# Four partial tables of sums become two in an edge-attention kernel

## What was changed

`ACC` goes from 4 to 2. Tile k of a group adds to table k % 2 and waits on the semaphore of the add two back in place of the one four back; the semaphores themselves stay one for each k, so that the waits on a whole group's adds, which protect the buffers, are as before. The zero fills become 10 and the loads of a `collect` batch two. `collect` makes one addition for each batch in place of three.

```diff
--- before.py
+++ after.py
@@ -50,7 +50,7 @@
 CHUNKS = P // H
 CT = NT // CHUNKS
 LINE = CT * P
-ACC = 4
+ACC = 2
 AROWS = NP + P
 ZC = 10
 BIG = float(2 ** 100)
@@ -1090,9 +1090,9 @@
                     pool.wait_ge(s_idx, g + 1)
                     pool.sem_inc(s_turn, 1)
                     for k in range(G):
-                        wait_count(pool, s_sent[k], 16 * g)
+                        wait_count(pool, s_sent[(k + ACC) % G], 16 * (g + k // ACC))
                         pool.sem_inc(s_added, 1)
-                        pool.indirect_dma_start(c.acc_dram[k][:, :], bass.IndirectOffsetOnAxis(ap=idx[:, r, k:k + 1], axis=0),
+                        pool.indirect_dma_start(c.acc_dram[k % ACC][:, :], bass.IndirectOffsetOnAxis(ap=idx[:, r, k:k + 1], axis=0),
                                                 rows[:, r, k, 0:F], None, compute_op=ALU.add).then_inc(s_sent[k], 16)
                 each_group(pool, scatter)
                 for k in range(G):
@@ -1263,14 +1263,13 @@
     with ExitStack() as t:
         sb = lambda n, s, d: t.enter_context(nc.sbuf_tensor(n, s, d))
         cin = sb("co_rows", [P, 2, ACC, BW, F], F32)
-        part = sb("co_parts", [P, 2, 2, BW * F], F32)
         tot = sb("co_totals", [P, 2, BW * F], F32)
         ps = [t.enter_context(nc.psum_tensor(f"ps_co{b}", [P, 512], F32)) for b in range(2)]
         with nc.Block() as block:
             @block.sync
             def _(sp):
                 def load(g, b):
-                    wait_count(sp, s_add, 3 * (g - 1))
+                    wait_count(sp, s_add, g - 1)
                     for n in range(ACC):
                         sp.dma_start(cin[:, b, n, 0:batch_size(g), :],
                                      batch_rows(c.acc_dram[n], g)).then_inc(s_in[b], 16)
@@ -1283,16 +1282,13 @@
                     rows = lambda n: cin[:, b, n].rearrange("p w f -> p (w f)")[:, 0:m]
                     dve.wait_ge(s_in[b], ACC * batch_count(g, b))
                     wait_count(dve, s_tr, g - 1)
-                    for n in range(2):
-                        dve.tensor_tensor(part[:, b, n, 0:m], rows(2 * n), rows(2 * n + 1), ALU.add).then_inc(s_add, 1)
-                    dve.wait_ge(s_add, 3 * g + 2)
-                    dve.tensor_tensor(tot[:, b, 0:m], part[:, b, 0, 0:m], part[:, b, 1, 0:m], ALU.add).then_inc(s_add, 1)
+                    dve.tensor_tensor(tot[:, b, 0:m], rows(0), rows(1), ALU.add).then_inc(s_add, 1)
                 each_batch(dve, add)
 
             @block.tensor
             def _(pe):
                 def turn(g, b):
-                    pe.wait_ge(s_add, 3 * g + 3)
+                    pe.wait_ge(s_add, g + 1)
                     wait_count(pe, s_out, g - 1)
                     for k in range(batch_size(g)):
                         ins = pe.transpose(ps[b][:, k * P:(k + 1) * P], tot[:, b, k * F:(k + 1) * F], c.ident[:, :])
```

## The program it belongs to

```python
ex = jnp.exp(scores - seg_max[src])
seg_sum = jax.ops.segment_sum(ex, src, num_segments=N)
weights = ex / seg_sum[src]
weighted = v[src] * weights[:, :, None]
out = jax.ops.segment_sum(weighted, dest, num_segments=N)
out = out.reshape(N, F)
return out @ Wo.T + bo
```

## Where the time went without the edit

| | |
|---|---|
| median of 3 runs | 6024.91 us (6021.35 to 6027.73) |
| profiled execution: time, span | 6024.16 us, 6022.4 us |
| zero fills of the tables issued | from 144.46 us, 20 DMAs of 640 KB |
| indirect adds of `weigh` | 832, first starts at 2778.9 us, last at 4316.9 us |
| GpSimd busy in 3400 to 3800 us | 334.13 of 400 us |
| `collect` | first load issued at 4332.0 us, last addition starts at 4387.6 us |
| DMA share and rate in 4332 to 4389 us | 0.79, 225 GB/s |

### Profiler output for the unedited kernel

One profiled execution on the slowest core, in us unless ns is written; L12 is line 12 of the kernel. 1 busy time (PEld: TensorE's weight loads), 2 busy tenths in 40 slices (PEclk: granted clock), 3 DMA queues, 4 the chain that ended last, 5 costly groups with the idle time before them and its releaser, 6 DMA issues. The chain is left out here.

```text
span 6022.4 us, 83104 instructions
## 1 busy us (share of the span) xinstructions
PE 2947.0 (49%) x21843; PEld 2590.9 (43%) x21844; DVE 2392.6 (40%) x6222; ACT 761.3 (13%) x1621; POOL 3863.7 (64%) x4105
## 2 busy tenths in 40 slices
PE   6444444432232222214656566666364666666666
PEld 4333333322222222214556555555243666656564
DVE  6555555542232222366333333333234333333334
ACT  0111111100000000001111111111021222222122
POOL 0688888885666666624888888888503655566561
PEclk9755556555666656657887778777656888888788
DMA  2200000003222222202433443433431222222222
GB/s 89 89 12 11 11 11 11 11 10 106 63 70 66 68 66 65 66 21 19 36 35 35 36 35 35 36 35 35 79 89 49 62 60 61 62 61 62 60 63 59
DMA packets 310857, 293.26 MB, mean 49 GB/s; under 512 B 61667, under 2 KB 251552, under 8 KB 309791
## 3 DMA queue, kind: packets, MB, share of 16 engines
q0 software_dynamic: 198144, 170.19, 18.2%
q1 hardware_dynamic: 109790, 109.45, 6.2%
q10 hardware_dynamic: 2880, 13.11, 0.5%
HBM read 198.61 MB, written 93.92 MB: 49 GB/s over the span
## 5 line engine op out<-in xcount | busy, mean ns | idle before, releaser
L1095 POOL DMA_INDIRECT sums_dram<-we_merged_rows,we_idx x832 | 1286.1, 1546 | 420.4 <-issue 194.9
L1727 POOL DMA_INDIRECT ed_bg<-b_rows_dram,ed_idx x832 | 801.4, 963 | 537.8 <-issue 289.8
L802 POOL DMA_INDIRECT sc_k<-k_rows_dram,sc_idx x832 | 796.5, 957 | 429.8 <-issue 244.4
L657 POOL DMA_INDIRECT records_dram<-rec_out,row_idx x784 | 774.8, 988 | 206.6 <-issue 112.5
L888 PE MATMUL ps_q<-tab,sc_oht 128*128 x1664 | 312.0, 365 | 787.4 <-DVE sc_oht L817 534.7
L888 PEld LDWEIGHTS ps_q<-tab,sc_oht 128*128 128x128 f32 x1664 | 292.8, 274 | 805.3 <-issue 804.7
L1246 PE MATMUL ps_merged<-we_rows,we_same_dst 128*128 128x129 f32 x1664 | 334.9, 364 | 587.8 <-issue 443.0
L1761 DVE TENSOR_TENSOR vals<-vals,ps_ed_s 128x128 f32 x832 | 239.1, 287 | 821.7 <-PE ps_ed_s L1858 398.1
L1246 PEld LDWEIGHTS ps_merged<-we_rows,we_same_dst 128*128 128x128 f32 x1664 | 285.9, 259 | 623.5 <-issue 612.4
L1148 DVE SCALAR_TENSOR_TENSOR we_firsts<-we_merged_rows,lane_unmark,two_marks 128x4 f32<-128x4 f32 x208 | 46.3, 222 | 1014.2 <-ACT we_merged_rows L1191 1014.2
L832 DVE TENSOR_TENSOR sc_prods<-ps_q,sc_k 128x1024 f32<-128x1024 f32 x104 | 127.2, 1223 | 804.5 <-remote 715.2
(11 more groups left out here) (282 smaller groups left out, 6187.0 us busy)
## 6 DMA issues: line engine op xcount, KB each, us to landing
sc_lane_rows<-lanes_dram SPq DMA_DIRECT2D x104, 256.0 KB
ed_lane_rows<-lanes_dram SPq DMA_DIRECT2D x104, 256.0 KB
sc_k<-k_rows_dram,sc_idx POOLq DMA_INDIRECT x832
sums_dram<-we_merged_rows,we_idx POOLq DMA_INDIRECT x832
ed_bg<-b_rows_dram,ed_idx POOLq DMA_INDIRECT x832
sums_dram<-zero_rows ACTq DMA_DIRECT2D x20, 640.0 KB, 10.1
records_dram<-rec_out,row_idx POOLq DMA_INDIRECT x784
co_rows<-sums_dram SPq DMA_DIRECT2D x48, 256.0 KB, 4.0
```

Source lines behind the costliest of these rows:

```text
L657: pool.indirect_dma_start(c.rec_rows, bass.IndirectOffsetOnAxis(ap=idx[:, b, j:j + 1], axis=0), out[:, b, j, :], None, bounds_check=SLOTS ...
L802: pool.indirect_dma_start(kg[:, r, k * F:(k + 1) * F], None, c.k_dram[:, :], bass.IndirectOffsetOnAxis(ap=idx[:, r, k:k + 1], axis=0)).the ...
L1095: pool.indirect_dma_start(c.acc_dram[k][:, :], bass.IndirectOffsetOnAxis(ap=idx[:, r, k:k + 1], axis=0), rows[:, r, k, 0:F], None, compute ...
L1727: pool.indirect_dma_start(bg[:, r, k * F:(k + 1) * F], None, c.b_dram[:, :], bass.IndirectOffsetOnAxis(ap=idx[:, r, k:k + 1], axis=0)).the ...
```

## On the chip

The edit cost 2.4% of the run time.

The kernel after takes 6170.6 us (8 runs, 6166.5 to 6177.3) against 6026.9 us before (8 runs, 6016.6 to 6028.5): a ratio of 1.0242, with a 95% interval of 1.0231 to 1.0253. It is 2.4% slower, where 0.5% faster was forecast, and outside the range.

What follows compares the result with a forecast made beforehand. Weighing was taken as bound by GpSimd's adds and collecting by its loads; 6024.9 - 25 (collecting) - 8 (zero fills) + 4 (late landings) gave about 5996 us, range 5985 to 6022 us.

Steps and rivals of the forecast that it cites:

- What decides is whether landing fits between two issues: Weighing: landing plus start, 2.06 us, fits the 2.15 us after the add two back, so the 3.70 us cadence holds.
- Landing takes at most 1.90 us: Weighing: an add lands at most 1.90 us after its issue ends, read from a ScalarE copy waiting for an add.
- GpSimd starts a DMA within 0.16 us of a wait: Weighing: after a wait for a result GpSimd starts its DMA within 0.16 us, making 2.06 us with landing.
- The wait's 0.30 us gap as the worst case: Weighing: 0.30 us follows a 1.95 us landing, two adds take 3.80 us, kernel about 6040 us; slower by over 0.2%: 0.13.
- Half the loads of collecting save 25 us: Collecting: half the bytes and one addition cut a batch from about 4.4 to 2.3 us, 25 us less.
- Half the zero fills save 8 us: Start of placing: ten fills free ScalarE's queue sooner, its first copy starts at about 160.2, 8 us less.
- priced at 4 us: Weighing: 4 us allowed for late landings under the nearer wait, since half the slack that hid them is gone.

## Review

### Why the prediction was wrong

**The main cause.** The kernel was forecast 0.5% faster and became 2.4% slower, because each indirect add had to wait for the one two back, and GpSimd needs 0.82 us on average from passing such a wait to starting the add. The add two back lands, and the wait is passed, 1.77 us after its issue ends; then come 0.82 us, and 1.55 us of issue. Two adds take 4.14 us where they took 3.70, and 416 such pairs are the 181 us by which weighing grew (1539.5 to 1720.6 us). With four tables kept and this wait alone put in, the kernel took 6212.6 us against 6022.8; with the wait three back it took 6025.3 us, the time of before.

**What decides is whether landing fits between two issues: right.** The prediction gave an add 0.30 + 1.55 + 0.30 = 2.15 us from the end of issue of the one two back, and asked whether landing and start fit into it. That was the right question. The need was 1.77 + 0.82 = 2.59 us, 0.44 us too long, and 0.44 x 416 = 183 us.

**Landing takes at most 1.90 us: right.** Landing is the time from the end of an add's issue until a wait for it is passed. The bound was read from ScalarE's copy, which waits for the same adds. The mean is 1.77 us with two tables, and 1.79 with four tables and the same wait. With a quarter of the bytes in each add (on another chip) it fell to 1.54 us, and the period of two adds from 4.14 to 3.92 us, so it is a term of the chain. The Trainium skill, in "DMA: Bandwidth & Descriptors" (Anatomy of one DMA), puts about 2.0 us of fixed time on a DMA from GpSimd and most of it on the receipt of the write. The trace agrees in kind: three quarters of the bytes taken away saved 0.23 of 1.77 us.

**GpSimd starts a DMA within 0.16 us of a wait: the step that failed.** The row read for it is a DMA of the placing stage that starts 0.16 us after a copy on GpSimd itself, "<-POOL rec_out". The code shows that it does not wait for that copy: it waits for the copy before, which was done before the previous DMA was issued. In the trace of the kernel before, the copy waited for is the first row here, and the queue's record of the passed wait is in 202.6 to 202.8 us:

```profile
202.44 0.20 POOL L644 COPY rec_out<-records 128x16 f32<-128x16 f32 x1
202.80 0.98 POOL L657 DMA_INDIRECT records_dram<-rec_out,row_idx  x1 [0.16 <-issue]
203.79 0.20 POOL L644 COPY rec_out<-records 128x16 f32<-128x16 f32 x1
```

```profile
L656 POOLq EVENT_SEMAPHORE  x1: 17/17/17, 202.7 to 202.7; - x1
```

That is 1.47 us ahead of the DMA's start at 204.15. The name in the bracket was what came last on the engine, not what was waited for, so 0.16 us is the gap between two operations whose waits were long passed. A real wait stood in the trace of before, in the scoring stage:

```profile
2600.80 0.16 DVE L812 CAST sc_idx<-records 128x8 int32<-128x8 f32 x1
...
2601.80 0.94 POOL L802 DMA_INDIRECT sc_k<-k_rows_dram,sc_idx  x1 [7.25 <-DVE sc_idx L812]
```

GpSimd had sat idle for 7.25 us, VectorE made the row numbers by 2600.96, and the indirect DMA started at 2601.80: 0.84 us later. In that stage GpSimd came idle to 26 such waits, and from the queue's record of the passed wait to the start it took 0.77 to 0.86 us each time. With 0.84 us in place of 0.16 the sum would have been 1.90 + 0.84 + 1.55 = 4.29 us for two adds in place of 3.70, and the forecast slower by far.

**The wait's 0.30 us gap as the worst case: wrong in size.** The strongest case on the other side was that the whole 0.30 us gap comes after the landing, for about 6040 us. But 0.30 us is what is left between two DMAs when the queue has already dealt with the next one. In the kernel before, a wait was passed 4.09 us before its add started, and the start-up lay hidden under the two adds in front; this cost could be seen in no gap of that stage. The Trainium skill, in "Advanced Engine Details and Errata" (Sequencer Loop), says that further instructions are read and queued while earlier ones run. The trace agrees: 4.09 us ahead with the wait four back, 2.22 us with three back, 0.82 us with two back.

**Half the loads of collecting save 25 us: right.** The stage went from 57.3 to 32.8 us, 24.5 us less, with one addition of 0.66 us for each batch where three stood.

**Half the zero fills save 8 us: right, and partly given back.** ScalarE's first copy of placing moved from 168.04 to 159.07 us. The first record was sent 8.0 us sooner, and 6.5 us of that was left when weighing began.

Both savings show in the kernel with four tables and the near wait: its span was 6208.2 us, and that of two tables with the same wait 6167.8, 40.4 us less. Of these, 24.5 us are in collecting and 6.7 before weighing; 9.4 us are in weighing itself, which neither saving explains. The savings were real; the wait that pays for them was priced at 4 us and cost 181.

### What to carry to other kernels

Before a wait is moved nearer on an engine whose queue runs ahead, add up landing, the start after the wait, and the issue itself, and take the start from an instruction that truly had to wait with its engine idle; a gap between operations whose waits were passed long before tells nothing of it. Check in the code what the named releaser of a gap is waited for at all. Here one more add of distance (three back) was free, and the last one cost 3%: a lead is worth nothing until it runs out, and then each missing part of a microsecond is paid once for each turn of the chain.

### What the runs showed of the hardware

- From a passed wait to the start of an indirect add two back GpSimd took 0.76 us (median; 0.82 mean) with four tables or two, and with rows of 512 or of 128 bytes (0.83 mean); for indirect gathers in the scoring stage it took 0.80 us (median of 26). The Trainium skill, in "GPSIMD Engine Reference" (Elementwise — side-by-side cycle accounting), names two software hops in the dispatch of a GpSimd instruction. The trace shows the time as a whole, and does not show whether these hops are in it.
- In 7% of the adds of the kernel after (58) it was over 0.9 us, up to 2.15 us. Before 36 of these GpSimd had only its usual 0.30 us of idle time, so the add in front held them up. Before the other 22 it sat idle for longer. The mean's 0.06 us over the median is about 25 of the 181 us.
- Adds that follow one another into the same table in HBM, the next one only after the last has landed, landed no later with two tables than with four (1.77 and 1.79 us from the end of issue to the passed wait).
- Of GpSimd's idle time between the adds of the kernel after, 391.4 us are named "issue" and 42.4 us DMA, though it is the wait for a DMA that lengthened this idle time by 181 us: the landing mostly ended before the issue of the add in front did, so it was not the last event in the gap, and still it set the time.
